# Attention loop of a fused cross-attention and FFN kernel: the value product and the output projection change places

**Profiler page.** One profiled execution on the slowest core, in us unless ns is written; L12 is line 12 of the kernel. 1 busy time (PEld: TensorE's weight loads), 2 busy tenths in 40 slices (PEclk: granted clock), 3 DMA queues, 4 the chain that ended last, 5 costly groups with the idle time before them and its releaser, 6 DMA issues.

```text
span 409.2 us, 6328 instructions
## 1 busy us (share of the span) xinstructions
PE 392.9 (96%) x2128; PEld 323.9 (79%) x2128; DVE 267.7 (65%) x522; ACT 206.2 (50%) x511; POOL 174.1 (43%) x158
## 2 busy tenths in 40 slices
PE   8999799999999999999999999999999999999991
PEld 7659687679788878888888788888788888878890
DVE  3578958648353475623476567688587677868886
ACT  4564357643324324254487655665566565564321
POOL 0498478933500000085253333254546375365410
PEclk9999999999999999999999999999999999999997
DMA  7999923233544999799975765572927649220021
GB/s 260 393 399 412 305 69 143 116 98 134 181 141 119 287 402 290 256 308 319 318 239 135 184 174 122 160 187 92 230 71 206 176 135 253 98 70 20 22 87 51
DMA packets 45951, 78.40 MB, mean 192 GB/s; under 512 B 4704, under 2 KB 29280, under 8 KB 45024
## 3 DMA queue, kind: packets, MB, share of 16 engines
q1 hardware_dynamic: 45632, 77.48, 60.8%
q10 hardware_dynamic: 288, 0.52, 0.4%
HBM read 45.48 MB, written 29.36 MB: 183 GB/s over the span
## 4 chain that ended last, share of the span: by engine, by line
PE 77%; DVE 12%; DMA 4%; ACT 3%; issue 2%; SPq 1%; POOL 1%; DVEq 0%; ACTq 0%
PE psum L97 14%; PE psum L99 14%; PE psum L98 14%; PE psum L1509 6%; PE psum L1537 5%; PE psum L1539 4%; PE psum L1538 4%; DMA o_t<-o_t 2%; DVE xs L961 2%; PE psum L1422 2%; PE psum L1424 2%; PE psum L1423 2%; PE psum L1582 2%; PE psum L1379 2%; PE psum L1387 2%; PE psum L1374 2%
## 5 line engine op out<-in xcount | busy, mean ns | idle before, releaser
L515 POOL TENSOR_TENSOR probs<-probs,small_all 128x1024 f32<-128x1024 f32 x32 | 60.7, 1895 | 81.9 <-DVE small_all L1073 81.9
L705 ACT ACTIVATE probs<-psum,small_all 128x256 f32<-128x256 f32 x128 | 59.3, 485 | 3.8 <-DVE small_all L1066 3.8
L714 ACT CAST p_t<-psum 128x512 fp32r<-128x512 f32 x64 | 34.5, 592 | 36.5 <-PE psum L1509 36.5
L1085 DVE TENSOR_TENSOR o_t<-psum,o_t 96x512 fp32r<-96x512 f32 x32 | 22.0, 686 | 43.8 <-ACT o_t L721 43.8
L998 DVE SCALAR_TENSOR_TENSOR stage<-psum,stage 128x512 fp32r<-128x512 f32 x24 | 16.6, 692 | 41.3 <-ACT stage L674 41.3
L1078 DVE TENSOR_TENSOR p_t<-psum,p_t 128x512 fp32r<-128x512 f32 x64 | 40.8, 679 | 0.0
L1066 DVE TENSOR_REDUCE small_all<-psum 128x4 f32<-128x1024 f32 x32 | 38.8, 1212 | 2.2 <-PE psum L99 1.5
L97 PE MATMUL psum<-hid_hi,q_hi 128*128 128x512 f32 x96 | 38.2, 398 | 0.0
L99 PE MATMUL psum<-hid_hi,q_lo 128*128 128x512 f32 x96 | 37.5, 391 | 0.0
L97 PE MATMUL psum<-k_t,q_t 96*128 96x256 f32 x128 | 37.5, 293 | 0.0
L98 PE MATMUL psum<-hid_lo,q_hi 128*128 128x512 f32 x96 | 37.5, 390 | 0.0
(11 more groups left out here) (181 smaller groups left out, 1002.2 us busy)
## 6 DMA issues: line engine op xcount, KB each, us to landing
q_t<-q_scratch SPq DMA_DIRECT2D x32, 384.0 KB, 8.2
q_scratch<-stage SPq DMA_DIRECT2D x24, 384.0 KB, 6.3
v_scratch<-stage_v SPq DMA_DIRECT2D x16, 384.0 KB, 3.2
k_t<-k_scratch SPq DMA_DIRECT2D x8, 768.0 KB, 5.9
val<-v_scratch SPq DMA_DIRECT2D x8, 768.0 KB, 4.6
k_scratch<-stage SPq DMA_DIRECT2D x12, 384.0 KB, 3.7
q_raw<-in_w_q SPq DMA_DIRECT2D x6, 512.0 KB, 7.6
q_scratch<-stage SPq DMA_DIRECT2D x24, 128.0 KB, 6.7
```

Of the source, the lines that this page charges most:

```text
L515: nc.gpsimd.tensor_tensor(probs[j % 3][:], probs[j % 3][:], rinv[j % 2][:].unsqueeze(2).to_broadcast([P, G, 2 * P]), ALU.mult)\
L705: ins = nc.scalar.activation(probs[j % 3][:, h, :], scores(j)[:, h, :], ACT.Exp, bias=neg_max[j % 2][:, h:h + 1], accum_out=rsum[j % 2][:, ...
L714: nc.scalar.copy(p_t[j % 2][:, HI, c, :], bank(PT_BANK[c])).then_inc(pt_hi, 1)
```

**Timings so far.**

| what | us |
| --- | --- |
| median of 3 runs (lowest to highest) | 410.22 (410.14 to 410.32) |
| the profiled execution: its own time | 410.99 |
| the profiled execution: span | 409.2 |
| TensorE (PE) busy in the span | 392.9 (96%) |
| VectorE (DVE), ScalarE (ACT), GpSimd (POOL) busy | 267.7, 206.2, 174.1 |
| PE busy from 200 to 225 us | 24.28 of 25.00 |
| PE busy from 225 to 250 us | 24.57 of 25.00 |
| PE busy from 300 to 325 us | 25.00 of 25.00 |
| PE busy from 378 to 409 us | 22.20 of 31.00 |

**Task.**

```python
hidden = jnp.concatenate([context, latents], axis=1)        # 8 x 256 x 512
q = (latents @ Wq.T).reshape(b, q_len, H, HD)               # H = 16, HD = 96
k = (hidden @ Wk.T).reshape(b, s_len, KV, HD)               # KV = 4
v = (hidden @ Wv.T).reshape(b, s_len, KV, HD)
...
scores = jnp.einsum('bkgqd,bksd->bkgqs', q, k) * scale
attn = jax.nn.softmax(scores.astype(jnp.float32), axis=-1).astype(q.dtype)
out = jnp.einsum('bkgqs,bksd->bkgqd', attn, v)
out = out.reshape(b, H, q_len, HD).transpose(0, 2, 1, 3).reshape(b, q_len, H * HD)
return out @ Wo.T
```

**Change tried.** In each round of TensorE's loop `attend(j - 1)` is issued before `merge(b - 1, g)` and not after it.

```diff
@@ -1660,10 +1660,10 @@
                     prob_transpose(j)
                     if j == HEADS - 1:
                         dense_transpose(B - 3, j)
+                    if j >= 1:
+                        attend(j - 1)
                     if b >= 1:
                         merge(b - 1, g)
-                    if j >= 1:
-                        attend(j - 1)
                     if g == 3 and 2 <= b < B - 1:
                         dense_transpose(b - 2, j)
                     if g == 0 and b >= 3:
```

**Predicted.** The prediction took TensorE's stream as the bound, so the reordering acts only where TensorE waits: +1.39 - 0.62 = +0.77 us, plus 0.1 us in the tail, gave 411.1 us, with a range of 410.3 to 411.8 us.

**Outcome.** Change in run time: +0.27%.

| | before | after |
| --- | --- | --- |
| median (lowest to highest), 14 runs each | 410.24 us (409.83 to 411.27) | 411.30 us (410.93 to 412.76) |
| the profiled execution: its own time | 410.99 us | 411.33 us |
| the profiled execution: span | 409.2 us | 409.5 us |

The ratio of after to before is 1.0027, with a 95% interval of 1.0021 to 1.0034: the changed kernel is slower by 1.06 us. The two spans differ by 0.3 us only. Before the traces are compared, one has to ask why: the profiled execution of the kernel before took 0.75 us more than the median of its runs, that of the changed kernel 0.03 us more. So the trace of before probably holds something that its usual runs do not have.

What follows compares the result with a forecast made beforehand.

Steps and rivals of the forecast that it cites:

- The new wait in round 4: Round j=4: the value product, moved ahead, waits for VectorE's last read of its PSUM bank; +1.39 us.
- The wait of 0.62 us for the DMA move in round 6: Round j=6: the projection's wait for the DMA move of o_t goes, with the product ahead of it; -0.62 us.
- "The order of two neighbours should not matter" in the gapless stretch: TensorE's stream from about 232 us to 385 us, without a gap: swapping the two neighbours should change nothing.
- The tail: After the last full projection, ending 1.39 us later: VectorE's later idle 1.21 us takes up most; 0.1 us added.
- The rival: Follow-up theory: loss from all rounds' order or the tail; old order in round 4 alone stays 411.0 to 411.4 us; no chance given.

**Why the prediction was right in its time, and where its parts were not.**

The kernel became slower by 1.06 us, from 410.24 to 411.30 us. The main cause is one new wait in round 4 (counted from 0), the first round that has an output projection. There the product of probabilities and values wants its one PSUM bank (a part of the buffer that matmuls write) 1.3 us before VectorE has read the head before out of it. TensorE idles 1.28 us there in the trace. With the old order in this round alone the changed kernel took 409.92 us, 1.38 us less; with the new order in this round alone the kernel before took 411.71 us, 1.49 us more.

The prediction said 411.1 us. Point by point:

- **The new wait in round 4** was forecast at 1.39 us, as the difference between VectorE's end of reading and the time at which the product would want to start. Right in mechanism and size: 1.38 to 1.49 us by the runs. The reading could not come sooner, since it hangs on work of the rounds before, in which nothing was reordered: it began at 220.43 us in the trace before and at 220.19 us after, at the same distance from the transposes of the round (1.55 and 1.53 us). The projection used to stand in front of the product for 2.16 us and hid the wait.
- **The wait of 0.62 us for the DMA move in round 6, to be gained back**, is where the sum failed most in one term. The wait was in the trace. But the profiled execution had taken 410.99 us where the median was 410.22 us, and that hint was passed over. A second trace of the kernel before showed 0.44 us, and both profiled executions come to 410.32 us without their wait. The usual run has little of it to give back: the new order in round 4 alone cost 1.49 us (at least 1.2 us by its interval), all of the longer round, with nothing returned in round 6. In the traces of all four kernels with another order the move landed before the projection could have used it in either order, so none of them shows the new order hiding a late move.
- **"The order of two neighbours should not matter" in the gapless stretch** failed. It was argued from the stream alone. With the new order each round from 7 to 29 is some 0.03 us shorter, in every trace that has this order, and with the new order in rounds 5 to 30 alone the kernel took 409.55 us, 0.67 us less than before. The last six of the projection's nine matmuls start 0.227 us apart behind the product and 0.231 us in front of it (means of rounds 8 to 28). What shortens them was not settled.
- **The tail** was put at 0.1 us, since VectorE has idle time later; it is 0.37 us by the runs. The step that failed was to look for slack on VectorE only. By the trace TensorE itself waits: its first projection matmul of the last batch needs the low part of head 30, which stands behind the residual (the addition that needs the last full projection) in VectorE's program, and the residual now comes later. Keeping the old order in the last round as well brought 409.92 down to 409.55 us.

So the forecast of 0.87 us came near 1.06 us partly by luck, because two misses cancelled: the 0.62 us that were not gained stand against the 0.67 us of shorter rounds that were not foreseen. By the runs the sum is 1.49 - 0.67 + 0.37 = 1.19 us, where 1.06 us were measured. With 1.38 us for round 4 it is 1.08 us, but that is no check: these three numbers are steps from one kernel to the next and must add up to the whole.

The rival, that the loss lies in the order of all rounds or in the tail, falls: with the old order kept in round 4 alone, the new order elsewhere is no slower than the old (409.92 against 410.22 us), and with round 31 kept too it is faster.

The Trainium skill, "PSUM — Partial Sum Buffer", section "PSUM bank collisions raise a hardware error", says that nothing in the chip keeps a matmul from writing a bank that another engine reads, so the program has to guard it by a semaphore. The trace shows such a guard at work, a product that starts 0.15 us behind the read; what an unguarded write would do, no run here shows.

**What to carry to other kernels.**

An order that costs nothing in a steady loop can cost at its edges: look at the first round that has all its parts and at the last, for each one-bank buffer, and ask what stood between its reader and its next writer. Here the best of the orders tried, 409.55 us, takes the new order in the steady rounds and the old one at both ends.
Before a wait in a trace is counted as a gain, compare the profiled execution's own time with the median of the runs: if it is longer by about that wait, as here by 0.77 us with a wait that lengthened its round by 0.67 us, the wait may not be the usual run's.

**What the runs showed of the hardware.**

The spacing of equal matmuls depended on their place in a round without a wait in the record: averaged over rounds 8 to 28, the nine projection matmuls of 512 columns started 0.227 to 0.230 us apart behind the value product, by their place in the round. With the projection first it was 0.225 to 0.236 us, but for the first, right behind the transposes, which was 0.31 us ahead of the second; with the product first, the product's first had these 0.31 us. This repeated in all traces of either order, at a granted clock of 1.00. The Trainium skill, "TensorE: Matmul & The Clock Gate", section "Back-to-back issue gap", gives 216 ns for an isolated gap at 512 columns, and 131 ns for a sustained stream; the trace agrees with neither, and its 225 to 236 ns stand.

A wait for a DMA move of 32 KB of `o_t` lengthened one round of the kernel before by 0.67 us in one execution and by 0.44 us in another, with the same instructions. The move's first part landed 10.0 and 10.1 us behind its issue there, and 8.7 to 9.2 us behind it in the four traces of kernels with another order, none of which has the wait.
